# The last expert outputs of an image block: their products and sums dealt anew to ScalarE, VectorE and GpSimd

### What does this kernel compute?

```python
probs = jax.nn.softmax(logits, axis=-1)
idx = jnp.argmax(probs, axis=-1)                  # one of E = 8 experts
...
hmid = jax.nn.relu(jnp.einsum('ecd,edf->ecf', buf, w1) + b1[:, None, :])
ybuf = jnp.einsum('ecf,efd->ecd', hmid, w2) + b2[:, None, :]
y_tok = ybuf[idx, pos_g] * (prb * kept)[:, None]
y = jnp.nan_to_num(y, nan=0.0, posinf=10000.0, neginf=-10000.0)
...
t = t + y
```

### What does the change do?

ScalarE multiplies columns 2 and 5, in eight pieces of 64 values of each token, each piece with its own scale. VectorE multiplies the other six, and sums columns 0, 2, 6 and 7 by a reduction; GpSimd joins 1, 3, 4 and 5. The finish is done in three parts: columns 0 and 1 after column 3, columns 2 and 3 after column 5, columns 4 to 7 at the end, and there are three stores. Waits follow whoever weighs or joins a column.

```diff
--- before.py
+++ after.py
@@ -547,8 +547,8 @@
             inv_std(7)
             inv_std(8)
 
-            for j in range(POOL_JOINS):
-                pool.wait_ge(sem("y_prod"), j + 1)
+            for j in POOL_JOINS:
+                pool.wait_ge(sem(weighed_by(j)[0]), weighed_by(j)[1])
                 base = YP + 512 * (j % YP_SLOTS)
                 for half in (4 * C, 2 * C):
                     step(gp.tensor_tensor(bigv(base, [1, half]), bigv(base, [1, half]), bigv(base + half, [1, half]), ALU.add))
@@ -695,6 +695,17 @@
                 hf, f = divmod(n, 2)
                 sc.activation(bigv(H1 + f * J * P + 512 * hf, [1, 512]), bank(n, 0, P, [1, 512]), ACT.Relu
                               ).then_inc(sem("h1"), 1)
+
+            act.wait_ge(sem("cw1"), 1)
+            for j in ACT_WEIGHS:
+                act.wait_ge(sem("y_ps"), j + 1)
+                if j - YP_SLOTS in POOL_JOINS:
+                    act.wait_ge(sem("joined"), POOL_JOINS.index(j - YP_SLOTS) + 1)
+                for e in range(E):
+                    last = sc.activation(bigv(YP + 512 * (j % YP_SLOTS) + C * e, [1, C]),
+                                         bank(Y_BANKS[j % len(Y_BANKS)], 0, P, [1, C], off=C * e),
+                                         ACT.Copy, scale=cw[:, j, e:e + 1])
+                last.then_inc(sem("y_act"), 1)
 
 
         @block.tensor
@@ -1093,7 +1104,8 @@
             for j in range(J):
                 pe.wait_ge(sem("h1"), 2 * (j // HJ) + 2)
                 if j >= len(Y_BANKS):
-                    pe.wait_ge(sem("y_prod"), j - len(Y_BANKS) + 1)
+                    signal, count = weighed_by(j - len(Y_BANKS))
+                    pe.wait_ge(sem(signal), count)
                 for f in range(2):
                     last = mm(bank(Y_BANKS[j % len(Y_BANKS)], 0, P, [1, E * C]), bigv(H1 + f * J * P + j * P, [1, P]),
                               w_21[:, f, :], start=(f == 0), stop=(f == 1))
@@ -1625,7 +1637,8 @@
             step(v.tensor_reduce(den[:, :], je(ex), AX.X, ALU.add))
             step(v.reciprocal(m2[:, :], den[:, :]))
             step(v.tensor_tensor(wtok[:, :], lost[:, :], m2[:, :], ALU.mult))
-            step(v.tensor_tensor(je(cw), je(oh1), bc(wtok), ALU.mult))
+            v.tensor_tensor(je(cw), je(oh1), bc(wtok), ALU.mult).then_inc(sem("cw1"), 1)
+            dve.wait_ge(sem("cw1"), 1)
             dve.wait_ge(sem("b2_ps"), 1)
             step(v.tensor_tensor(bigv(BW, [C, J], [1, C]), bank(5, 0, P, [C, J], [1, C]),
                                  V(wtok, 0, 0, [[1, P], [1, J], [0, C]]), ALU.mult))
@@ -1633,8 +1646,8 @@
             def weigh(j):
 
                 dve.wait_ge(sem("y_ps"), j + 1)
-                if j >= YP_SLOTS:
-                    dve.wait_ge(sem("joined"), min(j - YP_SLOTS + 1, POOL_JOINS))
+                if j - YP_SLOTS in POOL_JOINS:
+                    dve.wait_ge(sem("joined"), POOL_JOINS.index(j - YP_SLOTS) + 1)
                 v.tensor_tensor(bigv(YP + 512 * (j % YP_SLOTS), [C, E], [1, C]),
                                 bank(Y_BANKS[j % len(Y_BANKS)], 0, P, [C, E], [1, C]),
                                 V(cw, 0, j * E, [[1, P], [1, E], [0, C]]), ALU.mult).then_inc(sem("y_prod"), 1)
@@ -1642,8 +1655,7 @@
             def finish(cols):
 
                 j0, nj = cols.start, cols.stop - cols.start
-                if j0 < POOL_JOINS:
-                    dve.wait_ge(sem("joined"), min(cols.stop, POOL_JOINS))
+                dve.wait_ge(sem("joined"), sum(j < cols.stop for j in POOL_JOINS))
                 step(v.tensor_tensor(ysum[:, cols, :], ysum[:, cols, :], bigv(BW + j0 * C, [C, nj], [1, C]), ALU.add))
                 ys = V(ysum, 0, j0 * C, [[1, P], [1, nj * C]])
                 n = nj * C
@@ -1658,9 +1670,11 @@
                 v.copy_predicated(V(x0, 0, j0 * C, [[1, P], [1, n]]), finite, total).then_inc(sem("x4"), 1)
 
             for j in range(J):
-                weigh(j)
-                if j >= POOL_JOINS:
-                    dve.wait_ge(sem("y_prod"), j + 1)
+                if j not in ACT_WEIGHS:
+                    weigh(j)
+                if j not in POOL_JOINS:
+                    signal, count = weighed_by(j)
+                    dve.wait_ge(sem(signal), count)
                     step(v.tensor_reduce(ysum[:, j, :], bigv(YP + 512 * (j % YP_SLOTS), [1, C], [C, E]), AX.X, ALU.add))
                 for cols, at in zip(LAST, FINISH_AT):
                     if at == j:
@@ -1674,6 +1688,13 @@
         return bass.AP(tensor=t.tensor, offset=t.offset + off, ap=[list(d) for d in dims])
     return bass.AP(tensor=t, offset=off, ap=[list(d) for d in dims])
 
+
+
+def weighed_by(j):
+
+    if j in ACT_WEIGHS:
+        return "y_act", ACT_WEIGHS.index(j) + 1
+    return "y_prod", sum(k not in ACT_WEIGHS for k in range(j + 1))
 
 
 DISPLACED = [w for w in range(N0 * N0) if not (w // N0 in (0, N0 - 1) and w % N0 in (0, N0 - 1))]
@@ -1728,9 +1749,10 @@
 IDLE_BETWEEN = {}
 HIDDEN_AT = {1: (4,), 2: (5, 6), 3: (7,)}
 
-LAST = (slice(0, 4), slice(4, J))
-FINISH_AT = (4, 7)
-POOL_JOINS = 6
+LAST = (slice(0, 2), slice(2, 4), slice(4, J))
+FINISH_AT = (3, 5, 7)
+POOL_JOINS = (1, 3, 4, 5)
+ACT_WEIGHS = (2, 5)
 Y_BANKS = (6, 7, 0, 1)
 
 SUM0, OWN0 = 4 * 512, 5 * 512
```

### Where does the old version spend its time?

The page is one execution under the profiler, slowest core; times in us unless marked ns, Lnnn a source line. Parts: engine busy times, 40 slices in busy tenths (PEclk is TensorE's granted clock), DMA queues, the critical chain, the costliest instruction groups (busy, mean ns, idle before and its releaser), DMA issues.

```text
span 272.0 us, 3157 instructions
## 1 busy us (share of the span) xinstructions
PE 230.9 (85%) x1006; PEld 131.3 (48%) x1011; DVE 191.2 (70%) x480; ACT 60.2 (22%) x102; POOL 136.6 (50%) x195
## 2 busy tenths in 40 slices
PE   0999988987999979979798777789899988999980
PEld 0736467863345623224524233557577856434430
DVE  7797889997894886473506799898877138425486
ACT  1221953210001282614114000101001212311000
POOL 5400009885990619712600899999997002000760
PEclk9999999999999889999999999999999999999996
DMA  3526991000000000000059000000000000000000
GB/s 93 173 69 147 208 227 70 0 2 0 2 0 1 2 1 1 0 0 2 0 123 202 2 4 0 0 2 0 2 0 0 0 2 1 0 2 0 0 19 19
DMA packets 5760, 9.39 MB, mean 35 GB/s; under 512 B 2390, under 2 KB 2926, under 8 KB 5742
## 3 DMA queue, kind: packets, MB, share of 16 engines
q1 hardware_dynamic: 5742, 9.18, 14.5%
HBM read 7.48 MB, written 1.69 MB: 34 GB/s over the span
## 4 chain that ended last, share of the span: by engine, by line
PE 39%; DVE 30%; POOL 16%; issue 7%; ACT 6%; DMA 1%; DVEq 1%; ACTq 0%; POOLq 0%
POOL ring L265 13%; PE ps L1058 5%; PE ps L960 4%; PE ps L810 4%; DVE ps L1225 3%; PE ps L928 3%; PE ps L792 3%; PE ps L986 2%; DVE cm L1172 2%; DVE ring L289 2%; PE ps L725 2%; PE ps L862 2%; POOL big L554 2%; PE ps L840 2%; PE ps L978 1%
## 5 line engine op out<-in xcount | busy, mean ns | idle before, releaser
L265 POOL TENSOR_TENSOR ring<-big 128x384 f32<-128x384 f32 x72 | 57.7, 850 | 16.9 <-DMA big<-pad 16.5
L299 POOL TENSOR_TENSOR big<-big 128x512 f32<-128x512 f32 x30 | 31.9, 1092 | 34.7 <-DMA big<-pad 30.0
L960 PE MATMUL ps<-ring,ident 128*128 128x384 f32 x100 | 36.0, 499 | 8.4 <-POOL ring L265 5.6
L1555 DVE TENSOR_TENSOR ps<-ps,ring 128x384 f32<-128x384 f32 x46 | 25.8, 560 | 6.4 <-PE ps L960 5.1
L960 PEld LDWEIGHTS ps<-ring,ident 128*128 128x128 f32 x100 | 17.7, 190 | 23.1 <-DVE ring L265 5.0
L435 POOL TENSOR_TENSOR rstd<-veps,mhalf 128x4 f32<-128x4 f32 x8 | 8.2, 1027 | 38.9 <-DVE veps L1124 38.8
L792 PE MATMUL ps<-ring,ident 128*128 128x192 f32 x126 | 23.8, 337 | 3.8 <-DVE ring L289 3.6
L792 PEld LDWEIGHTS ps<-ring,ident 128*128 128x128 f32 x126 | 20.1, 190 | 7.6 <-DVE ring L289 7.6
L716 PE MATMUL ps<-zero 128*128 128x512 bf16 (+1 forms) x96 | 21.8, 372 | 0.3 <-issue 0.2
L554 POOL TENSOR_TENSOR big<-big 128x256 f32<-128x256 f32 (+1 forms) x12 | 7.6, 633 | 28.4 <-DVE big L1638 27.8
L265 DVE TENSOR_TENSOR ring<-big,ps 128x384 f32<-128x384 f32 x36 | 19.4, 545 | 0.1
(11 more groups left out here) (282 smaller groups left out, 399.5 us busy)
## 6 DMA issues: line engine op xcount, KB each, us to landing
big<-pad SPq DMA_DIRECT2D x8, 392.0 KB, 9.7
big<-pad SPq DMA_DIRECT2D x8, 240.0 KB, 5.6
w<-in_w_dram SPq DMA_DIRECT2D x2, 512.0 KB
w<-in_w_dram SPq DMA_DIRECT2D x2, 256.0 KB
pad<-img SPq DMA_DIRECT2D x8, 64.0 KB, 2.1
pad<-zero SPq DMA_DIRECT2D x1, 484.0 KB, 3.8
pad<-zero SPq DMA_DIRECT2D x1, 400.0 KB, 4.3
x<-in_x_dram SPq DMA_DIRECT2D x1, 256.0 KB, 2.8
```

The source lines that it names most:

```text
L265: return eng.tensor_tensor(V(ring, 0, slot * SP, [[1, P], [NJ * C, 3], [C1, NJ * G1], [1, C1]]), bigv((py + dy) * SLAB1 + (dx + j0) * C, [ ...
L299: return eng.tensor_tensor(dst, bigv(wy * SLAB0 + wx * C, [C0, J * G0], [1, C0]), table, ALU.mult)
L960: mm(bank(1 + i % 2, 0, P, [1, SP]), ident[:, :], ring[:, slot * SP:slot * SP + SP], start=(n == 0), stop=(n == len(srcs) - 1)).then_inc(s ...
L1555: v.tensor_tensor(acc, acc, ring[:, slot * SP:slot * SP + SP], ALU.add).then_inc(sem("s_add"), 1)
```

### How long did it take before?

| what | value |
|---|---|
| median of three runs | 274.86 us (274.18 to 275.37) |
| the profiled execution's own time | 273.77 us |
| its span | 272.0 us |
| TensorE busy | 230.9 us (85%) |
| VectorE busy | 191.2 us (70%) |
| ScalarE busy | 60.2 us (22%) |
| GpSimd busy | 136.6 us (50%) |
| first product of a last output starts | 252.17 us |
| GpSimd's join of one column: two halvings, one addition | 1.26 and 0.32 us |
| a VectorE product of 128x64 (L1628) | 0.226 us |
| finish of columns 0 to 3 | 259.71 to 263.04 us |
| finish of columns 4 to 7 | 267.17 to 269.86 us |

### Did it help?

The edit cost 0.53% of the run time.

| | before | after |
|---|---|---|
| median | 275.25 us (8 runs, 274.18 to 275.76) | 276.57 us (8 runs, 275.63 to 277.66) |
| profiled execution's own time / span | 273.77 / 272.0 us | 277.66 / 276.0 us |
| VectorE busy | 191.2 us | 194.0 us |
| ScalarE busy | 60.2 us | 63.8 us |
| GpSimd busy | 136.6 us | 133.4 us |

The kernel became slower: ratio 1.0053, 95% interval 1.0029 to 1.0077, about 1.3 us by the medians (276.57 - 275.25). The times of before are eight now, three of them those shown ahead of the prediction.

The account below looks back on a forecast made before the run. VectorE was taken to bound the end: from ScalarE's column 2 at about 257.4, 12.4 us of work, plus about 0.4 us lost per early finish, gives 270.6, 0.75 us later; forecast 275.6 us, range 274.5 to 276.7.

Parts of the forecast that it names:

- the chain: VectorE's unbroken run of waits from the first finish at 259.71 to 269.86, then 2.1 us for the last store.
- VectorE sets the end: Behind TensorE's end at 264.08, VectorE sets the end; work added from 259.71 on is paid in full.
- work moved off VectorE ahead of that is worth nothing: Before 259.71 VectorE mostly waits for TensorE and GpSimd, so taking work off it there gains nothing.
- 0.65 us more work: VectorE's balance: two products of 0.69 us each taken off, two sums of 1.01 us each added.
- ScalarE has column 2 ready 1.9 us after TensorE: ScalarE's column 2, ready at 255.5, takes eight pieces at up to 0.256 us each, to about 257.4; VectorE waits.
- a halved finish takes about 1.9 us undisturbed: Two-column finish on VectorE: seven operations, each about 0.13 us shorter than in the 2.69 us four-column finish; two cost 3.8.
- each early finish loses about 0.4 us to GpSimd: Both early finishes on VectorE start just as GpSimd starts a join, and each loses about 0.4 us.
- The sum: VectorE's work after ScalarE's column 2: 12.4 us, to 269.8 or 269.9; with losses to GpSimd 270.6, 0.75 us later.
- The strongest way to the other side: ScalarE's pieces follow at about 0.18 us, GpSimd spares small finishes: VectorE ends 269.2, time 274.2 us; faster by over 0.5%: 0.06.

### Why was the prediction right about the chain and wrong about its length?

The main cause of the slower kernel is the early finish on VectorE, made in two halves that both run beside GpSimd's joins. One finish over four columns took 3.33 us before; two over two columns take 2.61 and 3.21. That split alone, made in the kernel before, lengthens the stretch from the first product of the last outputs to the last copy from 17.69 to 18.69 us. There the two took 5.58 us, 2.25 more than the one; 0.91 of that is their fixed cost (3.60 us for two halves with GpSimd's halving additions left out, 2.69 for the undisturbed finish of four columns), and 1.34 a larger loss to GpSimd. The second cause is ScalarE's column 2, for which VectorE's sum has to wait: letting ScalarE multiply columns 2 and 5 on top of the rest adds 0.76 us (18.75 to 19.51). Together with 0.06 us for the two sums these make the 1.82 us by which the stretch grew, taken in this order; in the changed kernel one early finish in place of two takes off 0.64 us (to 18.87), and 1.18 us of the loss remain. GpSimd is what draws the halves out: with its halving additions left out of the changed kernel they take 1.80 us each and the stretch falls to 17.30. The times agree: 0.53% slower, interval 0.29 to 0.77%, where 1.82 of 275 us is 0.66%.

Point by point:

- That VectorE sets the end, and pays in full for work added from the first finish on: right. After the change VectorE has no idle time in the last 14.3 us before its last copy ends.
- That work moved off VectorE ahead of that is worth nothing: right, and it holds for added work as well. Before the change VectorE waited for TensorE in 4.0 of the 7.5 us ahead of that finish. Two more sums of 1.03 us each, on top of the split, cost 0.06 us, since they fell into those waits. The prediction's count of 0.65 us more work (two sums added, two products taken off) therefore explains nothing, and its own sum made no use of it.
- That ScalarE has column 2 ready 1.9 us after TensorE: right in the number, by luck in the way to it. The prediction took eight pieces at up to 0.256 us each. They took 0.330 us each but started about 0.20 us apart, so the eight took 1.75 us, and VectorE's sum of column 2 began 5.20 us after the first product, where the prediction had 5.23 (257.4 - 252.17).
- That a halved finish takes about 1.9 us undisturbed: nearly right. With GpSimd's halving additions left out it took 1.80. The prediction's own figures, seven operations each 0.13 us shorter, give 2.69 - 0.91 = 1.78, so only the addition was off.
- That each early finish loses about 0.4 us to GpSimd: **this is the step that failed.** They lost 0.81 and 1.41 us (2.61 and 3.21 less 1.80), 2.22 us together in place of 0.8. The prediction gave no working for its 0.4; it is a little over half of the 0.64 us that the finish of four columns had lost beside one join, as though the loss went with the length of the finish. It goes with the joins that overlap the finish. Over all kernels measured, a finish lost 0.64 us (four columns) or 0.80 to 0.81 (two columns) beside one join, and 1.16 to 1.41 us beside two or parts of two, whether it had two columns or four (1.21). Here each half met one whole join, and the second met the halvings of another, that of column 5, which the prediction did not place in time at all.
- The sum gave VectorE's end 0.75 us later; it came 1.82 us later. Putting 2.22 us in place of 0.8 and 1.80 in place of 1.9 gives 0.75 + 1.42 - 0.20 = 1.97. The two products that an early finish follows held VectorE 0.60 us each, where the sum had 0.70, which gives 1.77. So the step accounts for the miss, and what is left of it, 0.05 us, is in the gaps.
- The time of 275.6 us was 1 us short of the 276.57 measured. Of that, 0.39 us is the kernel before, whose median was 274.86 us on three runs and 275.25 on eight. The range of 274.5 to 276.7 held the result by its last 0.13 us, but most of the chance had gone to a change within 0.5%, and the kernel is 0.53% slower, with an interval (0.29 to 0.77%) that reaches to both sides of that line. The undersized loss to GpSimd is what kept the forecast below it: with 2.22 us and 1.80 us in their places it would have said 276.8.
- The strongest way to the other side, small finishes not held up by GpSimd, is what the kernel without GpSimd's halving additions shows: its stretch is 17.30 us, 0.39 us under before, and its ratio 0.9995 (0.9955 to 1.0036). The mechanism was there; its condition, a silent GpSimd, was not. The kernel before was not run with GpSimd silent, and would gain too (its early finish lost 0.64 us), so this does not show the new dealing to be better by itself.

What GpSimd does to VectorE: a `TENSOR_SCALAR` of 128x128 took 0.25 us without a join's halvings beside it and 0.66 us with them, and the first addition of a finish of four columns, with both inputs in SBUF, took 0.42 us with GpSimd silent and 0.93 us beside a join (in the changed kernel with one early finish). The product, which reads one input from PSUM, took 0.69 us in both cases (in the kernel before, the one at 252.17 alone and the one at 253.82 beside a halving). GpSimd is held up in turn: two halvings of 1.26 us took 1.78 beside the finish of four columns. The Trainium skill, page "SBUF — State Buffer", section "Who interferes with whom", says that VectorE shares its second pair of ports with GpSimd, that a VectorE instruction with two inputs in SBUF contends for it with a GpSimd instruction that reads SBUF, and that one in a mode that uses both ports contends too, where whoever issues first holds the pair for the whole instruction and the other is blocked. The same section of the Trainium skill says that a VectorE instruction with at most one input in SBUF, outside those modes, does not contend. The trace agrees for the addition (0.42 to 0.93 us) and for the product (0.69 us in both cases); in which mode the `TENSOR_SCALAR` ran no run shows.

What stays open: the part of the time ahead of this stretch. In the profiled executions it differed by 2.14 us at a granted clock of 0.95 against 1.00 between 135 and 170 us and 0.93 against 1.00 between 225 and 250, and the other way, 1.00 against 0.96, between 60 and 100. Two profiles of the changed kernel differ there by 0.87 us as well, and no run ties it to the change. A GpSimd that joins columns 0 to 5 beside ScalarE's products shortens the stretch to 18.68 us, which is no better than the 18.69 us of the kernel before with the finish split, since ScalarE's later column 2 moves its join beside the first early finish (2.96 us in place of 2.60). Its time did not become shorter (ratio 1.0059, interval 1.0023 to 1.0096), and that was not followed up.

### What carries over to other kernels?

Before a piece of work is cut up to start it earlier, lay each part beside the other engines' timeline: here the parts paid their fixed cost anew (two halves without a join beside them take 3.60 us where the whole takes 2.69), and each part paid again for the join that it overlapped. Before work is handed to an idle engine, look at who stands in a queue behind it: ScalarE took two products of 0.69 us off VectorE, and made VectorE's next instruction wait 2.73 us. And where an engine was idle, look at its waits and not at the busy time of what is moved there: 2.06 us of sums cost 0.06 us.

### What did the runs show of the hardware that was not expected?

- Beside GpSimd's joins, VectorE's short operations take up to 2.6 times as long: 128x128 `TENSOR_SCALAR` 0.25 to 0.66 us, `SCALAR_TENSOR_TENSOR` 0.29 to 0.72, `COPY_PREDICATED` 0.30 to 0.51. GpSimd mostly loses less: its two halvings took 1.26 us alone, 1.25 to 1.33 beside a finish of two columns, and 1.33, 1.37 and once 1.78 beside one of four.
- Eight ScalarE activations of 128x64 from PSUM, each with its own scale from SBUF, had a mean of 330 ns and took 1.75 us together, starting about 0.20 us apart: they overlap, so their count times their mean (2.64 us) overstates the group by 0.9 us. The Trainium skill, page "ScalarE: Activation LUTs", section "What ACT_TABLE_LOAD costs", says that an operand read by pointer adds about 93 ns and that activations back to back overlap by about as much; an estimate by its figures is 186 + 93 + 0.833 x 64 = 332 ns for one. The trace agrees with the 332 (330 ns measured), but not with the overlap: pieces of 330 ns that start about 200 ns apart overlap by some 130 ns.
- The stretch from the first product of the last outputs to the last copy was 19.51 us in both profiled executions of the changed kernel, while the time of its whole program ranged over 2.0 us in one set of eight runs and 1.4 in another. Here a difference of half a per cent was read better from the stage that changes than from the whole time.
